# New m inside the assignment's last chunk, and the readout's first chunk group by group

## The chip, the cores and the metric

The kernel runs on one core of a Trainium2 chip. Its engines are TensorE (PE, matmuls), VectorE (DVE), ScalarE (ACT), GpSimd (POOL) and SyncE (SP, which here only issues transfers). The time is the device's, in microseconds, from the start to the end of one execution; the median of several runs is what is compared.

## What is computed

Two layers on an image `x` of 2 x 512 channels x 64 x 64. The first is a Mamba layer behind a group norm, with its residual; its result, called x1 here, lies in the chip's memory when the second begins. The change touches the second layer alone, a memory with 1024 rows `m` of 512 values:

```python
xf = jnp.transpose(x, (0, 2, 3, 1)).reshape(-1, c)
xn = _l2norm(xf)
mn = _l2norm(m)
score = xn @ mn.T
idx = jnp.argmax(score, axis=1)
counts = jax.ops.segment_sum(jnp.ones(xf.shape[0], dtype=xf.dtype), idx, num_segments=k)
esum = jax.ops.segment_sum(xf, idx, num_segments=k)
emean = esum / (counts[:, None] + EPS_MEAN)
new_m = m * MOVING_AVG_RATE + emean * (1.0 - MOVING_AVG_RATE)
soft = jax.nn.softmax(score, axis=1)
out = soft @ new_m
...
x = x + _L1_conv_ref(_gn(x), L1_conv_m)
```

So every token adds itself to the row of `m` that is nearest to it, the new `m` is known only when all 8192 tokens have done so, and only then can the softmax of each token be multiplied by it.

## The kernel before

The tokens go in 16 chunks of 512 (`NG`). The second layer runs in two blocks of code with a barrier of all engines between them: `assign` and `readout`. Each engine follows its own list of instructions in the order in which it is written, and waits on semaphores; nothing reorders them.

**assign**, for each chunk: PE turns the tokens, multiplies them with the normalised `m` (`sc_ps`), DVE takes the maximum and its index and makes one-hot rows (`oh`), ACT takes the exponential, DVE divides by its sum, PE turns the softmax (`turn_exp`, into `tr_ps`) and ACT copies it to `et`, which SP stores to `soft` in memory. POOL adds the one-hot rows to `keep.count`. The sums by row of `m` run one chunk behind: in eight groups of 128 rows (`KK`), PE multiplies one-hot rows by tokens (`sums`, 8 matmuls to one of two banks `sum_ps`), and DVE adds the bank to `keep.sums` (`add`). The sums of group k wait until the add of group k-2 has freed its bank. The last chunk's own sums stand alone at the end of the block.

**readout**: PE first adds up the counts over the 128 partitions (8 matmuls with a column of ones), DVE makes `share = 0.001 / (counts + 1e-6)` and `m = 0.999 m + share * sums`, group by group. Every operand of a precise matmul is split in two parts: ACT rounds it (`nm_hi`, `e_hi`), and DVE subtracts to get the rest (`nm_lo`, `e_lo`); `split_matmul` then takes three matmuls for each product (lines 71 to 73). For each chunk POOL loads the softmax (`et`, 2 MB) and x1 (1 MB) into one of two buffers, ACT and DVE split the chunk as a whole, PE runs 96 matmuls (4 output banks, one after the other, 8 groups and 3 products each), DVE adds x1 and SP stores the result. In the trace lines 1744 to 1758 are DVE's way to the new `m` and its low part, 1763 is `e_lo`, 1709 and 1714 are ACT's copies, 1686 and 1688 POOL's loads, 1723 the counts, 1532 the sums, 1625 the adds; names begin with `as_` for assign, `ro_` for readout, `l_` and `l1s_` for tiles kept across blocks.

Of the kernel before, what the change touches and what calls it, by code (L numbers as in the profile page):

```python
# [1318 lines left out]
def assign(nc, keep, d):  # L1319
# [6 lines left out]
    with ExitStack() as ctx:  # L1326
# [175 lines left out]
        def _(pe):  # L1502
# [65 lines left out]
            for k in range(KK):  # L1568
                sums(NG - 1, 1, k)
                if k == 0:  # L1570
                    turn_exp(NG - 1, TT - 1)

        @block.vector
        def _(dve):
# [73 lines left out]
def readout(nc, keep, d):

    with ExitStack() as ctx:  # L1650
        w = Place(nc, ctx, "ro")
# [8 lines left out]
        s_step = w.sem("step")  # L1660
        s_one = w.sem("ones_set")
        s_cnt = w.sem("counts_done")
        s_nm = w.sem("new_m_done")
        s_nh = w.sem("new_m_hi")
        s_nl = w.sem("new_m_lo")
# [10 lines left out]
        def chunks(eng, body):  # L1676

            with eng.Fori(0, NG // 2) as i:
                for u in range(2):
                    body(2 * i + u, u, i)  # L1680

        @block.gpsimd
        def _(pool):
# [35 lines left out]
        def _(pe):  # L1719
            pe.sem_inc(s_o, 2 * KC)  # L1720
            pe.wait_ge(s_one, 1)
            for k in range(KK):
                last = nc.tensor.matmul(o_ps[:, 0, 0, k:k + 1], keep.count[:, k * P:(k + 1) * P], ones[:],
                                        start=True, stop=True)
            last.then_inc(s_cnt, 1)
            pe.wait_ge(s_nl, KK)
# [14 lines left out]
        def _(dve):
            dve.sem_inc(s_r, 2 * KC)  # L1742
            dve.sem_inc(s_el, 2)  # L1743
            nc.vector.memset(ones[:], 1.0).then_inc(s_one, 1)
            nc.vector.tensor_scalar(keep.m[:], keep.m[:], RATE, None, ALU.mult).then_inc(s_step, 1)
            dve.wait_ge(s_cnt, 1)
            nc.vector.tensor_scalar(share[:], o_ps[:, 0, 0, 0:KK], MEAN_EPS, None, ALU.add).then_inc(s_step, 1)
            dve.wait_ge(s_step, 2)
            nc.vector.reciprocal(share[:], share[:]).then_inc(s_step, 1)
            dve.wait_ge(s_step, 3)  # L1750
            nc.vector.tensor_scalar(share[:], share[:], 1.0 - RATE, None, ALU.mult).then_inc(s_step, 1)
            dve.wait_ge(s_step, 4)
# [127 lines left out]
```

## Time and profile before

| | before |
|---|---|
| median of 3 runs | 4932.2 us (4929.79 to 4934.46) |
| the profiled execution | 4925.77 us, its span 4924.1 us |
| busy share of the span | PE 94%, DVE 84%, POOL 69%, ACT 60% |
| granted clock of PE, mean of the span | 0.979 |
| assignment's last sums end, on PE | near 4545.3 us |
| first readout matmul | 4565.12 us |

Times in the rows are counted from the start of the span. A granted clock of 1.00 is the full rate of PE, 0.50 the lower of its two levels. Matmul durations overlap their successors, so the pace is read from start to start.

### The profile page before, as it was taken

The page shows a single profiled execution, that of the slowest core. Times are in us where ns is not written, and L with a number is a line of the kernel's source. Part 1 is how long each engine was busy: PE and PEld are TensorE (multiplying, and loading weights), DVE is VectorE, ACT ScalarE, POOL GpSimd, SP SyncE. Part 2 cuts the span into 40 slices and gives each one's busy share as a digit, 9 for nine tenths or more (in the row PEclk, how much of TensorE's full clock was granted, in tenths as well). Part 3 has the DMA queues.
Part 4 walks back from the last instruction along what each step waited for, and adds up shares of the span by engine and source line. Part 5 has one row for each costly group of instructions (what it writes and reads, how often), then busy time and mean ns, then how long its engine had stood idle before and what let it go on. Part 6 is the DMA issues. An engine that isn't in the chain of part 4 may idle for free. (4 is left out here: it accounts for less than half of the span.)

```text
span 4924.1 us, 120048 instructions
## 1 busy us (share of the span) xinstructions
PE 4649.7 (94%) x47160; PEld 2945.8 (60%) x47160; DVE 4135.4 (84%) x4348; ACT 2971.5 (60%) x6008; POOL 3377.7 (69%) x1680
## 2 busy tenths in 40 slices
PE   4999999995899999999999999999999899999999
PEld 4666666663455555555555555555554688887787
DVE  7888898887999999999999999999997676776332
ACT  1666666665777767767777777777765454454111
POOL 0577776775999999999999999999997222222000
PEclk9999999997999999999999999999999999999999
DMA  5344334334223332333233323332332111111453
GB/s 201 120 154 150 141 134 150 142 145 163 85 77 96 96 97 79 96 97 96 79 96 99 98 84 96 95 98 79 96 98 76 44 76 77 77 77 75 190 201 139
DMA packets 191786, 538.37 MB, mean 109 GB/s; under 512 B 15824, under 2 KB 15840, under 8 KB 181840
## 3 DMA queue, kind: packets, MB, share of 16 engines
q1 hardware_dynamic: 185920, 480.31, 29.0%
q0 software_dynamic: 5104, 51.35, 2.7%
q8 instruction: 345, 5.65, 0.5%
q14 instruction: 129, 1.06, 0.1%
q10 hardware_dynamic: 288, 0.00, 0.0%
HBM read 329.22 MB, written 202.38 MB: 108 GB/s over the span
## 5 line engine op out<-in xcount | busy, mean ns | idle before, releaser
L975 POOL TENSOR_TENSOR sc_hc<-sc_hc,sc_c_rep 128x1024 f32<-128x1024 f32 x1024 | 2397.4, 2369 | 191.8 <-ACT sc_state L988 189.3
L1176 DVE TENSOR_TENSOR_SCAN sc_hc<-l_m,sc_state,sc_ring 128x512 f32<-128x512 f32 x2048 | 2432.0, 1259 | 32.5 <-PE sc_ring L1099 27.4
L1020 ACT ACTIVATE l_m<-l1s_v,l_neg_a 128x512 f32<-128x512 f32 x2048 | 1351.8, 707 | 2.5 <-issue 1.5
L1099 PEld LDWEIGHTS sc_ring<-sc_diag,l1s_iota 64*64 64x64 f32 x32768 | 890.6, 133 | 703.2 <-issue 703.2
L1099 PE MATMUL sc_ring<-sc_diag,l1s_iota 64*64 64x128 f32 x32768 | 1102.6, 275 | 8.0 <-DVE sc_hc L1176 5.7
L1109 PE MATMUL sc_y_ps<-sc_hc,sc_fold 128*64 128x512 f32 x4096 | 1008.4, 614 | 27.2 <-POOL sc_hc L975 20.9
L988 ACT ACTIVATE sc_state<-sc_hc 128x2 f32<-128x2 f32 x1024 | 206.0, 201 | 647.1 <-DVE sc_hc L1176 647.1
L851 PE MATMUL sc_o_ps<-l1s_et,l_sums 128*128 128x512 f32 x1024 | 560.6, 634 | 8.7 <-ACT l_count L841 8.7
L1431 POOL TENSOR_TENSOR l_count<-l_count,as_oh 128x1024 f32<-128x1024 f32 x64 | 182.4, 2851 | 506.9 <-DVE as_oh L1614 506.9
L1109 PEld LDWEIGHTS sc_y_ps<-sc_hc,sc_fold 128*64 128x64 f32 x4096 | 251.5, 137 | 415.9 <-issue 381.3
L71 PE MATMUL fr_mm<-fr_xn_hi,l0f_w_in_hi 128*128 128x512 f32 x1024 | 436.9, 427 | 26.3 <-DVE fr_delta L675 11.8
L381 POOL TENSOR_TENSOR fr_du<-fr_du,fr_r 128x512 f32<-128x512 f32 x120 | 168.7, 1406 | 384.1 <-ACT fr_du L452 382.9
L72 PE MATMUL fr_mm<-fr_xn_hi,l0f_w_in_lo 128*128 128x512 f32 x1024 | 411.5, 402 | 0.0
L73 PE MATMUL fr_mm<-fr_xn_lo,l0f_w_in_hi 128*128 128x512 f32 x1024 | 411.1, 401 | 0.0
L666 DVE SCALAR_TENSOR_TENSOR fr_acc<-fr_xr,l0f_conv_w,fr_acc 128x512 f32<-128x512 f32 x384 | 290.3, 756 | 13.7
L1004 ACT ACTIVATE sc_diag<-sc_fold,sc_b_col 128x64 f32<-128x64 f32 x960 | 298.7, 333 | 0.0
L71 PEld LDWEIGHTS fr_mm<-fr_xn_hi,l0f_w_in_hi 128*128 128x128 f32 x1024 | 198.4, 194 | 109.6 <-ACT fr_e L441 41.7
L72 PEld LDWEIGHTS fr_mm<-fr_xn_hi,l0f_w_in_lo 128*128 128x128 f32 x1024 | 197.0, 192 | 58.4 <-issue 14.0
L73 PEld LDWEIGHTS fr_mm<-fr_xn_lo,l0f_w_in_hi 128*128 128x128 f32 x1024 | 196.5, 192 | 47.8
L1714 ACT ACTIVATE ro_e_hi<-ro_et 128x4096 fp32r<-128x4096 f32 x16 | 58.0, 3628 | 264.1 <-PE ro_o_ps L73 259.5
L71 PE MATMUL ro_o_ps<-ro_e_hi,ro_nm_hi 128*128 128x512 f32 x512 | 201.6, 394 | 15.7 <-DVE ro_e_lo L1763 15.7
L1769 DVE TENSOR_TENSOR ro_x<-ro_x,ro_o_ps 128x512 f32<-128x512 f32 x64 | 43.9, 686 | 200.6 <-PE ro_o_ps L73 200.4
(172 smaller groups left out, 6518.4 us busy)
## 6 DMA issues: line engine op xcount, KB each, us to landing
sc_duz<-spill SPq DMA_DIRECT2D x128, 768.0 KB, 6.0
l1s_v<-spill SPq DMA_DIRECT2D x256, 256.0 KB, 3.9
spill<-fr_z SPq DMA_DIRECT2D x64, 512.0 KB, 2.8
spill<-fr_u SPq DMA_DIRECT2D x32, 1024.0 KB, 8.7
spill<-fr_du SPq DMA_DIRECT2D x32, 1024.0 KB, 4.3
spill<-fr_delta SPq DMA_DIRECT2D x32, 1024.0 KB, 6.4
sc_c_rep<-bc SPq DMA_DIRECT2D x128, 256.0 KB, 4.3
soft<-l1s_et SPq DMA_DIRECT2D x16, 2048.0 KB, 6.2
```

What stands on the lines that cost most here:

```text
L71: nc.tensor.matmul(out, lhs[0], rhs[0], start=start, stop=False)
L72: nc.tensor.matmul(out, lhs[1], rhs[0], start=False, stop=False)
L73: return nc.tensor.matmul(out, lhs[0], rhs[1], start=False, stop=stop)
L666: last = nc.vector.scalar_tensor_tensor(acc[:, m % 2, :], xr[:, slot, i:i + T], keep.conv_w[:, m, i:i + 1], acc[:, m % 2, :], ALU.mult, AL ...
L851: done = nc.tensor.matmul(o_ps[:], w_out[:, i, m * P:(m + 1) * P], yg[:, u, i, :], start=(i == 0), stop=(i == KD - 1))
L975: nc.gpsimd.tensor_tensor(hc[:, p], hc[:, p], c_rep[:, 2 * q:2 * q + 2, :], ALU.mult).then_inc(s_hp, 1)
L988: nc.scalar.activation(state[:, i, 2 * p:2 * p + 2], hc[:, p, :, T - 1], ACT.Copy).then_inc(s_st, 1)
L1004: nc.scalar.activation(diag[:, u, n, k, :], fold[:], ACT.Copy, scale=b_col[:, k, n:n + 1]).then_inc(s_diag, 1)
L1020: nc.scalar.activation(da[:, p % 4, r, :], delta[:, i % 2, p % 2, :], ACT.Exp, scale=keep.neg_a[:, c:c + 1]).then_inc(s_da, 1)
L1099: done = nc.tensor.matmul(to[:, :, k::4], dut[rows, i % 2, k, HALF * h:HALF * h + HALF], diag[rows, u, 4 * q + c:4 * q + 4:2, k, :], start ...
L1109: done = nc.tensor.matmul(y_ps[HALF * h:HALF * h + HALF, :], fold[:], hc[:, 2 * q + h, r, :], start=False, stop=(q == 3 and r == 1), skip_ ...
L1176: nc.vector.tensor_tensor_scan(hc[:, p, r, :], da[:, p % 4, r, :], ring[:, SLOT[at], r::2], state[:, i, 2 * p + r:2 * p + r + 1], ALU.mult ...
```

## The change

- `assign` gets the tiles `share` and `ones`. Behind its loop DVE sets `ones`, multiplies `m` by 0.999, and does the first four adds of the last chunk; then come `share` and the new `m` of groups 0 to 3, and from there on the new `m` of a group follows its add.
- PE runs the 8 count matmuls between the last chunk's third and fourth sums, into `tr_ps`.
- SP loads the first softmax chunk into buffer 0 of `et`, ahead of its last store. `et` is therefore kept through the readout, which had two buffers of its own.
- In the readout ACT and DVE split the new `m` and the first softmax chunk in eight pieces each, in turn, and PE runs the first chunk with the group as the outer loop and the four banks inside it. Chunk 1 stands ahead of the loop too; the loop has seven passes in place of eight.
- POOL asks for x1 of chunk 0, softmax chunk 1 and x1 of chunk 1 at once, and waits for all pieces of the first chunk before it goes into its loop.

```diff
@@ assign @@
+        share = w.sb("share", [P, KK])
+        ones = w.sb("ones", [P, 1])
...
             chunks(sp, main)
+            sp.wait_ge(st_e[0], 16 * NG // 2 + 16)
+            sp.dma_start(et[:, 0], d.soft[0]).then_inc(keep.e_loaded, 16)
             store(NG - 1, 1)
-            for u in range(2):
-                sp.wait_ge(st_e[u], 16 * NG // 2 + 16)
+            sp.wait_ge(st_e[1], 16 * NG // 2 + 16)
...
+            def count_all():
+                pe.wait_ge(s_step, 1)
+                pe.wait_ge(s_ct, TT * NG + TT + 1)
+                pe.wait_ge(s_et, 2 * TT * NG + 2 * TT)
+                for k in range(KK):
+                    last = nc.tensor.matmul(tr_ps[:, 0, k:k + 1], keep.count[:, k * P:(k + 1) * P], ones[:],
+                                            start=True, stop=True)
+                last.then_inc(s_cnt, 1)
...
                 if k == 0:
                     turn_exp(NG - 1, TT - 1)
+                if k == 2:
+                    count_all()
...
+            def shares():
+                dve.wait_ge(s_cnt, 1)
+                nc.vector.tensor_scalar(share[:], tr_ps[:, 0, 0:KK], MEAN_EPS, None, ALU.add).then_inc(s_step, 1)
...
+            def new_m(k):
+                dve.wait_ge(s_ad, KK * (NG - 1) + k + 1 + 2)
+                nc.vector.scalar_tensor_tensor(keep.m[:, k, :], keep.sums[:, k, :], share[:, k:k + 1], keep.m[:, k, :],
+                                               ALU.mult, ALU.add).then_inc(s_step, 1)
...
             chunks(dve, main)
+            nc.vector.memset(ones[:], 1.0).then_inc(s_step, 1)
+            nc.vector.tensor_scalar(keep.m[:], keep.m[:], RATE, None, ALU.mult).then_inc(s_step, 1)
             for k in range(KK):
                 add(NG - 1, k)
-            dve.wait_ge(s_ad, KK * NG + 2)
+                if k == 3:
+                    shares()
+                    for before in range(3):
+                        new_m(before)
+                if k >= 3:
+                    new_m(k)
+            dve.wait_ge(s_step, KK + 5)
@@ readout @@
-        et = w.sb("et", [P, 2, KK, T])
+        et = keep.et
...
         def chunks(eng, body):
-            with eng.Fori(0, NG // 2) as i:
+            body(1, 1, 0)
+            with eng.Fori(1, NG // 2) as i:
...
-            chunks(pool, body)
+            pool.dma_start(x1[:, 0], d.x1[0]).then_inc(s_x[0], 16)
+            pool.dma_start(et[:, 1], d.soft[1]).then_inc(s_e[1], 16)
+            pool.dma_start(x1[:, 1], d.x1[1]).then_inc(s_x[1], 16)
+            pool.wait_ge(s_nl, 2 * KK)
+            with pool.Fori(1, NG // 2) as i:
...
+            act.wait_ge(keep.e_loaded, 16)
             for k in range(KK):
-                act.wait_ge(s_nm, k + 1)
                 nc.scalar.activation(nm[0][:, k, :], keep.m[:, k, :], ACT.Copy).then_inc(s_nh, 1)
+                nc.scalar.activation(ep[0][:, 0, k, :], et[:, 0, k, :], ACT.Copy).then_inc(s_nh, 1)
...
+            for k in range(KK):
+                pe.wait_ge(s_nl, 2 * k + 2)
+                for m in range(KC):
+                    last = split_matmul(nc, o_ps[:, 0, m, :], [t[:, k, m * P:(m + 1) * P] for t in nm],
+                                        [t[:, 0, k, :] for t in ep], k == 0, k == KK - 1)
+                    if k == KK - 1:
+                        last.then_inc(s_o, 1)
             chunks(pe, body)
...
             for k in range(KK):
-                dve.wait_ge(s_nh, k + 1)
+                dve.wait_ge(s_nh, 2 * k + 1)
                 nc.vector.tensor_tensor(nm[1][:, k, :], keep.m[:, k, :], nm[0][:, k, :].bitcast(F32),
                                         ALU.subtract).then_inc(s_nl, 1)
+                dve.wait_ge(s_nh, 2 * k + 2)
+                nc.vector.tensor_tensor(ep[1][:, 0, k, :], et[:, 0, k, :], ep[0][:, 0, k, :].bitcast(F32),
+                                        ALU.subtract).then_inc(s_nl, 1)
...
-            split(0, 0)
@@ program @@
+                keep.et = w.sb("et", [P, 2, KK, T])
+                keep.e_loaded = w.sem("first_softmax_loaded")
```

DVE's instructions from the last softmax division of the assignment on, before (`l_sums` the running sums, `l_m` the memory, `xN` equal instructions in a row; the two branches are the way from one block to the next):

```order
L1621 TENSOR_SCALAR l1s_e<-l1s_e,as_er 128x1024
L1625 TENSOR_TENSOR l_sums<-l_sums,as_sum_ps 128x512 x8
L1326 UNCONDITIONAL_BRANCH
L1740 UNCONDITIONAL_BRANCH
L1744 MEMSET ro_ones 128x1
L1745 TENSOR_SCALAR l_m<-l_m 128x4096
L1747 TENSOR_SCALAR ro_share<-ro_o_ps 128x8
L1749 RECIPROCAL ro_share<-ro_share 128x8
L1751 TENSOR_SCALAR ro_share<-ro_share 128x8
L1754 SCALAR_TENSOR_TENSOR l_m<-l_sums,ro_share,l_m 128x512 x8
L1758 TENSOR_TENSOR ro_nm_lo<-l_m,ro_nm_hi 128x512 x8
L1763 TENSOR_TENSOR ro_e_lo<-ro_et,ro_e_hi 128x4096
```

The same place now, up to the fifth group (the pairs of groups 5 to 7 follow in the same way, and then the two branches):

```order
L1637 TENSOR_SCALAR l1s_e<-l1s_e,as_er 128x1024
L1673 MEMSET as_ones 128x1
L1674 TENSOR_SCALAR l_m<-l_m 128x4096
L1641 TENSOR_TENSOR l_sums<-l_sums,as_sum_ps 128x512 x4
L1659 TENSOR_SCALAR as_share<-as_tr_ps 128x8
L1661 RECIPROCAL as_share<-as_share 128x8
L1663 TENSOR_SCALAR as_share<-as_share 128x8
L1668 SCALAR_TENSOR_TENSOR l_m<-l_sums,as_share,l_m 128x512 x4
L1641 TENSOR_TENSOR l_sums<-l_sums,as_sum_ps 128x512
L1668 SCALAR_TENSOR_TENSOR l_m<-l_sums,as_share,l_m 128x512
```

All of the new `m` has moved from behind the branches to ahead of them, among the adds; behind them stand only the subtractions, `nm_lo` and `e_lo` in turn.

ACT from the last turned softmax of the assignment on, before, with the semaphores that each waits for:

```order
L1473 ACTIVATE l1s_et<-as_tr_ps 128x4x128 [waits as_softmax_transposed] x4
L1326 UNCONDITIONAL_BRANCH
L1705 UNCONDITIONAL_BRANCH [waits barrier_Pool_Activation_PE_DVE_SP_release]
L1709 ACTIVATE ro_nm_hi<-l_m 128x512 [waits ro_new_m_done] x8
L1678 UNCONDITIONAL_BRANCH
L1678 ISA
L1713 ISA [waits ro_softmax_loaded0]
L1714 ACTIVATE ro_e_hi<-ro_et 128x4096 [waits ro_out_summed]
```

And now:

```order
L1478 ACTIVATE l_et<-as_tr_ps 128x4x128 [waits as_softmax_transposed] x4
L1326 UNCONDITIONAL_BRANCH
L1744 UNCONDITIONAL_BRANCH [waits barrier_Pool_Activation_PE_DVE_SP_release]
L1749 ACTIVATE ro_nm_hi<-l_m 128x512 [waits l1_first_softmax_loaded]
L1750 ACTIVATE ro_e_hi<-l_et 128x512
```

ACT's first copy no longer waits for a new `m` but for the first softmax load, and the pieces of both alternate (eight of each).

POOL from its last count adds on, before (`ro_x` is x1, `ro_et` the softmax):

```order
L1431 TENSOR_TENSOR l_count<-l_count,as_oh 128x1024 [waits as_counted,as_onehot_done] x8
L1326 UNCONDITIONAL_BRANCH [waits as_counted]
L1682 UNCONDITIONAL_BRANCH [waits barrier_Pool_Activation_PE_DVE_SP_gather]
L1678 UNCONDITIONAL_BRANCH
L1678 ISA
L1686 ISA [waits ro_e_lo_done]
L1686 DMA ro_et<-soft 128x4096
L1687 ISA
L1688 ISA [waits ro_out_stored0]
L1688 DMA ro_x<-x 128x2048
```

And now:

```order
L1436 TENSOR_TENSOR l_count<-l_count,as_oh 128x1024 [waits as_counted,as_onehot_done] x8
L1326 UNCONDITIONAL_BRANCH [waits as_counted]
L1715 UNCONDITIONAL_BRANCH [waits barrier_Pool_Activation_PE_DVE_SP_gather]
L1723 DMA ro_x<-x 128x2048
L1724 DMA l_et<-soft 128x4096
L1725 DMA ro_x<-x 128x2048
L1727 UNCONDITIONAL_BRANCH [waits ro_new_m_and_first_e_lo]
L1727 ISA
L1719 ISA [waits ro_e_lo_done]
L1719 DMA l_et<-soft 128x4096
```

The first load of softmax is gone from here, the one of chunk 1 stands second, and the load of chunk 2 comes behind the wait for the pieces.

## Rows read from the trace of the kernel before

**Rows 1.** The page: busy us, share of the span and instructions of each engine.

```profile
PE 4649.7 (94%) x47160; PEld 2945.8 (60%) x47160; DVE 4135.4 (84%) x4348; ACT 2971.5 (60%) x6008; POOL 3377.7 (69%) x1680
```

**Rows 2.** Windows, PE, readout: stretch, us, busy us (matmuls), granted clock, DMA share, GB/s.

```profile
4568.60:4918.60 350.00, 349.95 (x1529) 1.00 0.44 170
```

**Rows 3.** Timeline, PE: start, us, line, op, tiles, xcount, [idle before <-releaser].

```profile
4544.90 0.40 PE L1532 MATMUL as_sum_ps<-as_xt_lo,as_oh 128*128 128x512 f32 x1
4546.89 2.52 PE L1723 MATMUL ro_o_ps<-ro_ones,l_count 128*128 128x1 f32 x16 [1.60 <-DVE ro_ones L1744]
4565.12 0.79 PE L71 MATMUL ro_o_ps<-ro_e_hi,ro_nm_hi 128*128 128x512 f32 x1 [15.72 <-DVE ro_e_lo L1763]
```

**Rows 4.** Timeline, DVE, around the seam of the two blocks.

```profile
4529.35 1.72 DVE L1621 TENSOR_SCALAR l1s_e<-l1s_e,as_er 128x1024 f32<-128x1024 f32 x1
4530.99 0.67 DVE L1625 TENSOR_TENSOR l_sums<-l_sums,as_sum_ps 128x512 f32<-128x512 f32 x1
4534.13 0.69 DVE L1625 TENSOR_TENSOR l_sums<-l_sums,as_sum_ps 128x512 f32<-128x512 f32 x1 [2.46 <-PE as_sum_ps L1532]
...
4545.33 0.69 DVE L1625 TENSOR_TENSOR l_sums<-l_sums,as_sum_ps 128x512 f32<-128x512 f32 x1 [1.18 <-PE as_sum_ps L1532]
...
4546.78 2.29 DVE L1745 TENSOR_SCALAR l_m<-l_m 128x4096 f32<-128x4096 f32 x1
4549.45 0.17 DVE L1747 TENSOR_SCALAR ro_share<-ro_o_ps 128x8 f32<-128x8 f32 x1 [0.37 <-PE ro_o_ps L1723]
...
4550.09 5.39 DVE L1754 SCALAR_TENSOR_TENSOR l_m<-l_sums,ro_share,l_m 128x512 f32<-128x512 f32 x8
4555.40 4.90 DVE L1758 TENSOR_TENSOR ro_nm_lo<-l_m,ro_nm_hi 128x512 fp32r<-128x512 f32 x8
4560.57 4.42 DVE L1763 TENSOR_TENSOR ro_e_lo<-ro_et,ro_e_hi 128x4096 fp32r<-128x4096 f32 x1 [0.27 <-ACT ro_e_hi L1714]
```

**Rows 5.** Timeline, ACT, the readout's start.

```profile
4550.88 5.27 ACT L1709 ACTIVATE ro_nm_hi<-l_m 128x512 fp32r<-128x512 f32 x8 [17.98 <-DVE l_m L1754]
4556.92 3.62 ACT L1714 ACTIVATE ro_e_hi<-ro_et 128x4096 fp32r<-128x4096 f32 x1 [0.78 <-DMA ro_et<-soft]
4564.30 3.62 ACT L1714 ACTIVATE ro_e_hi<-ro_et 128x4096 fp32r<-128x4096 f32 x1 [3.76 <-DMA ro_et<-soft]
```

**Rows 6.** Timeline, POOL: the last count add and two loads.

```profile
4528.12 2.39 POOL L1431 TENSOR_TENSOR l_count<-l_count,as_oh 128x1024 f32<-128x1024 f32 x1 [7.67 <-DVE as_oh L1614]
4547.38 1.81 POOL L1686 DMA_DIRECT2D ro_et<-soft  x1 [16.87 <-DVEq L1743]
...
4549.71 0.53 POOL L1686 DMA_DIRECT2D ro_et<-soft  x1
```

**Rows 7.** Windows, PE, short stretches (columns as in Rows 2).

```profile
4545.30:4548.00 2.70, 1.11 (x10) 1.00 0.00 0
...
4548.00:4549.00 1.00, 1.00 (x7) 0.54 0.00 0
...
3866.00:3868.50 2.50, 2.50 (x11) 0.50 0.03 7
...
4565.20:4568.50 3.30, 3.30 (x8) 0.50 0.61 149
```

**Rows 8.** Timeline, DVE, its entry into the assignment's block.

```profile
3841.15 3.47 DVE L1575 MEMSET l_sums<- 128x4096 f32 x1 [1.40 <-PEq L81]
```

**Rows 9.** Timeline, SP, the last store of the softmax.

```profile
4532.93 0.33 SPq L1406 DMA_DIRECT2D soft<-l1s_et  x1
```

**Rows 10.** The page, DMA issues: engine, op, xcount, KB each, us to landing.

```profile
soft<-l1s_et SPq DMA_DIRECT2D x16, 2048.0 KB, 6.2
```

**Rows 11.** Timeline, PE, two idle times in the assignment.

```profile
3865.73 1.97 PE L1522 MATMUL as_tr_ps<-keep_ident,l1s_e 128*128 128x128 f32 x8 [4.07 <-DVE l1s_e L1621]
...
4143.76 1.06 PE L1509 MATMUL as_tr_ps<-keep_ident,l1s_v 128*128 128x128 f32 x8 [0.34 <-ACT l1s_et L1473]
```

**Rows 12.** Windows: stretch, us, PE, PEld, DVE, ACT, POOL busy, clock, DMA share, GB/s.

```profile
4550.00:4565.00 15.00, 0.00 (x0) 0.00 (x0) 14.68 (x18) 9.36 (x10) 0.76 (x2) 0.50 0.96 399
```

More of the change, by code:

```diff
@@ L1346, in assign @@
         sum_ps = w.ps("sum_ps", [P, 2, T])
+        share = w.sb("share", [P, KK])
+        ones = w.sb("ones", [P, 1])
+        s_step = w.sem("new_m_step")
+        s_cnt = w.sem("counts_done")
         s_x = keep.x_loaded
@@ L1652, in readout @@
         nm = [w.sb("nm_hi", [P, KK, DIM], F32R), w.sb("nm_lo", [P, KK, DIM], F32R)]
-        share = w.sb("share", [P, KK])
-        ones = w.sb("ones", [P, 1])
-        et = w.sb("et", [P, 2, KK, T])
+        et = keep.et
         ep = [w.sb("e_hi", [P, 2, KK, T], F32R), w.sb("e_lo", [P, 2, KK, T], F32R)]
@@ L1658, in readout @@
         o_ps = w.ps("o_ps", [P, 2, KC, T])
[L1660 to L1665, printed above, removed]
+        s_nh = w.sem("new_m_and_first_e_hi")
+        s_nl = w.sem("new_m_and_first_e_lo")
         s_e = [w.sem(f"softmax_loaded{i}") for i in range(2)]
@@ L1688, in body @@
                 pool.dma_start(x1[:, u], d.x1[g]).then_inc(s_x[u], 16)
-            chunks(pool, body)
+            pool.dma_start(x1[:, 0], d.x1[0]).then_inc(s_x[0], 16)
[3 more added lines that the diff above has]
+            with pool.Fori(1, NG // 2) as i:
+                for u in range(2):
+                    body(2 * i + u, u, i)
         @block.sync
@@ L1706, in _ @@
         def _(act):
+            act.sem_inc(s_eh, 1)
+            act.wait_ge(keep.e_loaded, 16)
             for k in range(KK):
-                act.wait_ge(s_nm, k + 1)
                 nc.scalar.activation(nm[0][:, k, :], keep.m[:, k, :], ACT.Copy).then_inc(s_nh, 1)
+                nc.scalar.activation(ep[0][:, 0, k, :], et[:, 0, k, :], ACT.Copy).then_inc(s_nh, 1)
             def body(g, u, i):
-                act.wait_ge(s_e[u], 16 * i + 16)
+                act.wait_ge(s_e[u], 16 * i + 16 * u)
                 act.wait_ge(s_o, KC * g + KC)
@@ L1720, in _ @@
             pe.sem_inc(s_o, 2 * KC)
[L1721 to L1726, printed above, removed]
             def body(g, u, i):
@@ L1742, in _ @@
             dve.sem_inc(s_r, 2 * KC)
[L1743 to L1752, printed above, removed]
+            dve.sem_inc(s_el, 3)
             for k in range(KK):
-                nc.vector.scalar_tensor_tensor(keep.m[:, k, :], keep.sums[:, k, :], share[:, k:k + 1], keep.m[:, k, :],
-                                               ALU.mult, ALU.add).then_inc(s_nm, 1)
-            for k in range(KK):
-                dve.wait_ge(s_nh, k + 1)
+                dve.wait_ge(s_nh, 2 * k + 1)
                 nc.vector.tensor_tensor(nm[1][:, k, :], keep.m[:, k, :], nm[0][:, k, :].bitcast(F32),
+                                        ALU.subtract).then_inc(s_nl, 1)
+                dve.wait_ge(s_nh, 2 * k + 2)
+                nc.vector.tensor_tensor(ep[1][:, 0, k, :], et[:, 0, k, :], ep[0][:, 0, k, :].bitcast(F32),
                                         ALU.subtract).then_inc(s_nl, 1)
@@ L1827, in program @@
                     keep.v = w.sb("v", [P, KC, T])
-                    keep.et = w.sb("et", [P, 2, KK, T])
                     keep.e = w.sb("e", [P, 2, KM])
```

5 lines of the change are left out of this document (added).

## The prediction

> **What bounds the kernel now.** I read the page's busy times first [rows 1]: TensorE (PE) is busy 94% of the span, so only time in which PE stands still is to be had. Then the readout as one stretch [rows 2]: from 4568.6 to 4918.6 us PE is busy for 349.95 of 350.00 us, in 1529 of the readout's 1536 matmuls, 0.229 us each. So whatever moves PE's first readout matmul forward moves the end by as much, as long as the second chunk is in time. Then PE around the seam between the two blocks [rows 3]: the last matmul of the assignment's sums starts at 4544.90, the counts run for 2.52 us after 1.60 us of idle, and the readout's first matmul comes only at 4565.12, after 15.72 us of idle. VectorE's (DVE) rows [rows 4] say what fills this: the last add ends at 4546.02; behind the block's barrier come m times 0.999 at 4546.78, share at 4549.45, new m until 4555.48, its low part until 4560.30, the low part of the softmax chunk until 4564.99. The barrier costs DVE 0.76 us. ScalarE (ACT) [rows 5] waits 17.98 us for new m and then 0.78 us for the softmax transfer, which GpSimd (POOL) issued at 4547.38 [rows 6]. From the readout's first instruction to its first long matmul: 4565.12 - 4546.78 = 18.34 us, all on the path.
>
> **The change part by part.**
>
> *Counts.* The 8 count matmuls (16 records) move between the third and the fourth of the last sums, so PE now runs them in line: 10 of the records took 1.11 us at full clock [rows 7], so 16 take 1.8; all 16 took 2.52 us in before, the end of them at a low clock [rows 3, 7]. I take 1.9, bounds 1.8 and 2.5. Their waits cost nothing: the last count add on POOL ended at 4530.51 [rows 6], and ones is set when DVE leaves the softmax at 4531.07.
>
> *m times 0.999* (2.29 us [rows 4]) now stands ahead of the first add, from 4531.07 to 4533.36. DVE was idle there for 2.46 us [rows 4]. The first add slips from 4530.99 to about 4533.3, and the sums of k=2, which need its buffer, start near 4534.1 instead of 4533.9: 0.2 us.
>
> *Adds, share, new m.* I put DVE and PE side by side. One set of sums takes 1.87 us (six of them from the add at 4534.13 to that at 4545.33 [rows 4]). Sums k=2 end at 4535.9, the counts at 4537.8, sums k=3 at 4539.65. Add 3 (0.69) ends at 4540.35; share takes 0.64 (4549.45 to 4550.09), to 4541.0; the four first new m, 0.67 each (8 took 5.39 [rows 4]), end at 4543.7. Add 4 comes only then, though its sums were ready at 4541.5, so sums k=6 wait for its buffer until 4544.4, where PE was ready at 4543.4: 1.0 us lost. Sums k=6 end at 4546.3, k=7 at 4548.15; DVE's pairs of an add and a new m keep up; the last add ends at 4548.9, the last new m at 4549.7, with bounds 4549.2 (counts 1.8, steps that overlap) and 4550.6 (counts 2.5, some 0.3 of waiting from step to step). Before, DVE was done at 4546.02: the tail grows by 3.7 us, 3.2 to 4.6. I take **3.9**, for the hand-overs between engines that the list leaves out.
>
> *The barrier* stays: 0.76. The other entry of DVE into a block, that into the assignment, has 1.40 us of idle [rows 8], so up to 0.64 more.
>
> *First softmax chunk.* SP now asks for it ahead of the last store, in a wait for the even buffer's store, which was issued a whole chunk earlier. Even if it stood behind the last store (issued at 4532.93 [rows 9], 6.2 us to landing [rows 10]), it would land by 4532.9 + 6.2 + 9.5 = 4548.6 (the first load on POOL took from 4547.38 to ACT's start at 4556.92 [rows 5, 6]), ahead of the readout. It costs nothing, and what is queued behind it on SP, the last store, was not due earlier.
>
> *The readout's start.* ACT rounds new m of group 0 (0.66: 8 took 5.27 [rows 5]) and softmax group 0 (the same size, taken alike), DVE subtracts behind each (0.61: 8 took 4.90 [rows 4]). PE can start 0.66 + 0.66 + 0.61 + some 0.15 of handing over = 2.1 us after the entry (bounds 1.9 and 2.6), instead of 18.34: **16.25 us less**. Group after group then comes every 1.2 to 1.3 us, while PE needs 12 matmuls, 2.7 us, for each: PE sets the pace, not the pieces. The four banks of the output are now filled in turn rather than one after the other; nothing in the even pace of [rows 2] shows a price of changing banks, so I count none.
>
> *Clock.* Before, the readout's first matmuls ran at the lower of the two levels (1.2 GHz, granted clock 0.50 [rows 7]) from 4565.12 to about 4568.6, which costs half of it, 1.7. In the changed kernel PE idles from 4548.15 to about 4552.7, some 4.5 us. Elsewhere in this trace an idle of 4.07 us [rows 11] was followed by such a stretch (0.50 from 3866.0 to 3868.5 [rows 7]). So that cost stays, 1.3 to 1.7; the end is 1.7 better if the clock doesn't fall. I take 0. The Trainium skill, "TensorE: Matmul & The Clock Gate", section "HAM oscillation — how this bites in real kernels", has it that matmuls behind such a gap start cold; by that rule nothing is gained here either, and the trace agrees (0.50 behind 4.07 us).
>
> *Second chunk.* POOL asks for x1 of chunk 0 first and then for softmax chunk 1, both at the readout's entry. Before, the second softmax load was issued at 4549.71 and released ACT at 4564.30, after 14.6 us in which the core moved 399 GB/s [rows 5, 6, 12]. Now it is second of three, behind 1 MB instead of 3: flowing from about 4553.4, with 3.1 to 4.2 MB at 0.4 MB/us it lands at 4561 to 4564, at worst 14.6 us after an issue near 4552.9: 4567.5. Then ACT 3.62 and DVE 4.42 [rows 4, 5]: 4575.6 at the latest. PE finishes chunk 0 near 4552.7 + 96 x 0.229 + 1.6 = 4576.3. In time, by 0.7 to 7 us.
>
> *Sum.* 16.25 - 3.9 = **12.35 us less**, rounded to 12.4. The profiled execution took 4925.77 us (its span 4924.1 and 1.7 around it) and would take 4913.4; the median of the runs shown is 4932.2, 6.4 above it, and becomes **4919.8**. That is 0.25%; about 0.2%, 9.9 us, is what a measurement of this kernel can tell from no change.
>
> **The rivals.**
>
> *The tail eats more.* The count matmuls are thin work; before, the clock fell in the midst of them (0.54 from 4548 on [rows 7]). If it falls in the tail, the sums behind run at half rate for some 3.4 us, 1.7 lost; with counts at 2.5 (0.6) and an entry of 1.40 instead of 0.76 (0.64), the gain is 12.4 - 2.9 = 9.5: 4922.7, within the bound. For it: the low rows at the counts. Against it: half of that stretch was plain idle, where sums run now. 0.16.
>
> *Softmax chunk 1 is late.* If its load is held back by x1 and the loads behind it, say 3 us past the worst case, PE stops for 2.3 us: 4922.1; at 6 us, 4925.1. For it: the 14.6 us. Against it: that load had 3 MB ahead of it. 0.06, half of it within 0.2%.
>
> *Entering the loop costs PE.* The loop's first pass used to begin under the 15.72 us of idle; now PE comes to it at full pace out of straight code. In the assignment PE goes into and out of two loops like this, and its idle there, 0.34 us in the row shown [rows 11], is put down to ACT; so I count nothing. A price is bounded by DVE's 1.40 at a block's entry [rows 8]: gain 11.0, 4921.2. The Trainium skill has a rule for it in "Runtime: NRT & Kernel Launch", section "Instruction fetch mechanics": a taken branch to code that isn't at hand stops the engine until it is fetched; the rows of PE don't show that. 0.06.
>
> *Slower: pieces too slow, clock low all through chunk 0.* If a pair of pieces took over 5.1 us instead of 1.3, PE would stop in each group even at the low clock, which might then not rise. 96 matmuls at 0.43 are 41.3 us instead of 22.0 plus 1.7: 17.6 us lost, net 5.2 slower, 4937.4. It decides only where a pair takes four times what its rows say. 0.04.
>
> **How the numbers follow.** Forecast 0.68, rivals 0.16, 0.06, 0.06 and 0.04. Faster by over 0.2%: 0.68 + 0.06 + half of 0.06 = 0.77; within 0.2%: 0.16 + 0.03 = 0.19; slower 0.04. Best end: the clock stays up (1.7) and the tail is at its lower bound (0.7), gain 14.8, 4917.4; the three runs reach 2.4 below their median, of which I add 1.4: 4916. Worst end that is kept: a gain of 7.6 (the tail's rival and 1.9 of waiting for chunk 1), 4924.6, and with the same 1.4, 4926.
>
> **What would show it.** Right: PE's idle ahead of its first readout matmul is 4 to 5 us instead of 15.72; new m stands among the last adds, and the last of them ends 3 to 5 us after 4546.02; PE idles about 1 us ahead of sums k=6; ACT's first readout copy comes within 1 us of the barrier; PE has no idle between the first chunk and the second. Wrong: PE idle inside chunk 0 or ahead of chunk 1, a stretch of low clock among the sums, or ACT waiting for the first softmax load.

## The result, and the profile after

| | before | changed |
|---|---|---|
| median, us | 4929.32 (8 runs, 4919.51 to 4934.46) | 4911.78 (8 runs, 4905.5 to 4914.89) |
| profiled execution, us (its span) | 4925.77 (4924.1) | 4914.89 (4913.2) |
| ratio | | 0.9964, 95% interval 0.9954 to 0.9974 |

Faster by 17.5 us between the medians; the interval is 12.8 to 22.7 us. Forecast were 12.4 us and 4919.8; 4911.78 lies below the range (4916 to 4926). The side was right, the size too small. The forecast time stood on 4932.2, the median of three runs; over eight runs it is 4929.32, so 2.9 of the 8.0 us by which the forecast missed lie in that base.

The page's busy line of the changed kernel answers to [rows 1] and gives PE a share of 95% instead of 94:

```profile
PE 4647.9 (95%) x47160; PEld 2948.7 (60%) x47160; DVE 4132.6 (84%) x4355; ACT 2970.8 (60%) x6015; POOL 3374.0 (69%) x1679
```

The stages ahead of the seam end some us earlier or later from one execution to the next, in every kernel here (between 4522.8 and 4536.4 us). So I count from a point that all kernels have, the end of the assignment's last division on DVE: 4529.35 + 1.72 = 4531.07 before [rows 4], 4533.49 + 1.72 = 4535.21 now. From there to the end of the span it was 4924.1 - 4531.07 = 393.03 us, and is 4913.2 - 4535.21 = **377.99: 15.04 us less**. That lies within the interval; the other 2.5 us between the medians are less than the stages ahead vary, and no step below rests on them.

DVE's timeline of the changed kernel (columns as in [rows 4]):

```profile
3844.93 3.47 DVE L1591 MEMSET l_sums<- 128x4096 f32 x1 [1.40 <-PEq L81]
...
4533.49 1.72 DVE L1637 TENSOR_SCALAR l1s_e<-l1s_e,as_er 128x1024 f32<-128x1024 f32 x1
4535.14 2.29 DVE L1674 TENSOR_SCALAR l_m<-l_m 128x4096 f32<-128x4096 f32 x1
...
4544.55 0.16 DVE L1659 TENSOR_SCALAR as_share<-as_tr_ps 128x8 f32<-128x8 f32 x1
...
4552.69 0.69 DVE L1641 TENSOR_TENSOR l_sums<-l_sums,as_sum_ps 128x512 f32<-128x512 f32 x1 [0.39 <-PE as_sum_ps L1537]
4553.41 0.75 DVE L1668 SCALAR_TENSOR_TENSOR l_m<-l_sums,as_share,l_m 128x512 f32<-128x512 f32 x1
4555.40 0.69 DVE L1788 TENSOR_TENSOR ro_nm_lo<-l_m,ro_nm_hi 128x512 fp32r<-128x512 f32 x1 [1.24 <-ACT ro_nm_hi L1749]
4556.01 0.68 DVE L1791 TENSOR_TENSOR ro_e_lo<-l_et,ro_e_hi 128x512 fp32r<-128x512 f32 x1
...
4570.09 4.43 DVE L1796 TENSOR_TENSOR ro_e_lo<-l_et,ro_e_hi 128x4096 fp32r<-128x4096 f32 x1 [4.96 <-ACT ro_e_hi L1755]
```

DVE's work of the assignment ends at 4554.16, 18.95 us behind the division; before, its last add ended 14.95 behind it. The first subtraction follows 1.24 us later, behind the barrier and ACT's first copy.

ACT's timeline of the changed kernel, which answers to [rows 5]:

```profile
4554.74 0.63 ACT L1749 ACTIVATE ro_nm_hi<-l_m 128x512 fp32r<-128x512 f32 x1 [17.70 <-PEq L1326]
4555.28 0.61 ACT L1750 ACTIVATE ro_e_hi<-l_et 128x512 fp32r<-128x512 f32 x1
...
4566.43 3.63 ACT L1755 ACTIVATE ro_e_hi<-l_et 128x4096 fp32r<-128x4096 f32 x1 [3.25 <-DMA l_et<-soft]
```

ACT's first copy is released by the block's entry, not by the softmax load. Chunk 1 is the one that waits for its load, 3.25 us, and DVE is done with it at 4570.09 + 4.43 = 4574.52.

PE's timeline of the changed kernel, which answers to [rows 3] (last row: chunk 1's first matmul):

```profile
4540.10 1.84 PE L1573 MATMUL as_tr_ps<-as_ones,l_count 128*128 128x1 f32 x16
...
4548.67 0.47 PE L1537 MATMUL as_sum_ps<-as_xt_hi,as_oh 128*128 128x512 f32 x1 [1.03 <-DVE l_sums L1641]
...
4556.75 0.80 PE L71 MATMUL ro_o_ps<-ro_e_hi,ro_nm_hi 128*128 128x512 f32 x1 [4.10 <-DVE ro_e_lo L1791]
4558.20 0.63 PE L71 MATMUL ro_o_ps<-ro_e_hi,ro_nm_hi 128*128 128x512 f32 x1
4559.48 0.63 PE L71 MATMUL ro_o_ps<-ro_e_hi,ro_nm_hi 128*128 128x512 f32 x1
...
4581.28 0.39 PE L71 MATMUL ro_o_ps<-ro_e_hi,ro_nm_hi 128*128 128x512 f32 x1
```

The readout's first matmul comes 4556.75 - 4535.21 = 21.54 us behind the division; before it was 4565.12 - 4531.07 = 34.05. **So the seam gained 12.51 us**, against 12.35 forecast, and the other 2.5 us came inside the readout, where none was forecast.

PE's windows of the changed kernel (columns as in [rows 2]), the last of which stands beside [rows 2]:

```profile
4540.10:4542.00 1.90, 1.90 (x18) 1.00 0.96 414
4542.00:4553.00 11.00, 9.62 (x40) 1.00 0.06 24
4553.00:4556.00 3.00, 0.00 (x0) 0.93 0.00 0
4556.00:4560.00 4.00, 3.25 (x8) 0.50 0.89 328
4560.00:4562.00 2.00, 2.00 (x6) 0.50 0.98 410
4560.00:4900.00 340.00, 340.00 (x1497) 1.00 0.46 184
```

The clock was high through counts and sums and nearly all of the idle stretch, and stood at 0.50 from the readout's first matmuls on. Between chunk 1's first matmul and the last, 1439 steps by the records' starts, a matmul took 226.7 ns; before, 228.9.

| from the division, us | before | changed | gained |
|---|---|---|---|
| to the readout's first matmul | 34.05 | 21.54 | 12.51 |
| low clock in chunk 0 (its time less 96 matmuls at the even pace) | 23.67 - 21.97 = 1.7 | 24.53 - 21.76 = 2.8 | -1.1 |
| 1536 matmuls at the even pace | 351.6 | 348.2 | 3.4 |
| last matmul's start to the end | 5.93 | 5.75 | 0.2 |
| sum | | | 15.0 |

Open were, then: what the parts of the change are worth at the seam, why the readout's matmuls run faster, and what the clock's fall costs.

### The profile page after: what moved, and what is told of

It is laid out like the page before. It is cut to its first block and busy times, and to the rows that moved or that the text cites. A ratio compares the mean times of both kernels' runs of the same rounds, so it can differ in the third digit from the quotient of the medians.

```text
span 4913.2 us, 120041 instructions
## 1 busy us (share of the span) xinstructions
PE 4647.9 (95%) x47160; PEld 2948.7 (60%) x47160; DVE 4132.6 (84%) x4355; ACT 2970.8 (60%) x6015; POOL 3374.0 (69%) x1679
## 5 line engine op out<-in xcount | busy, mean ns | idle before, releaser
L851 PE MATMUL sc_o_ps<-l_et,l_sums 128*128 128x512 f32 x1024 | 559.5, 633 | 10.0 <-ACT l_count L841 10.0
L851 PEld LDWEIGHTS sc_o_ps<-l_et,l_sums 128*128 128x128 f32 x1024 | 158.1, 191 | 89.5 <-issue 75.8
L71 PE MATMUL as_sc_ps<-l1s_mt_hi,as_v_hi 128*128 128x512 f32 x512 | 207.5, 405 | 2.8 <-issue 2.3
L1755 ACT ACTIVATE ro_e_hi<-l_et 128x4096 fp32r<-128x4096 f32 x15 | 54.5, 3632 | 250.3 <-PE ro_o_ps L73 247.1
```

The lines of the kernel that those rows point to most:

```text
L71: nc.tensor.matmul(out, lhs[0], rhs[0], start=start, stop=False)
L851: done = nc.tensor.matmul(o_ps[:], w_out[:, i, m * P:(m + 1) * P], yg[:, u, i, :], start=(i == 0), stop=(i == KD - 1))
```

## The experiments

Times of one run are given as they are; by themselves they can't tell a few us, for the reason above, so I read the stretch from the division to the end (393.03 before, 377.99 changed) and name its pieces.

**The parts at the seam.** First the early load alone undone: POOL asks for the first softmax chunk at the readout's entry.

```diff
             chunks(sp, main)
+            store(NG - 1, 1)
             sp.wait_ge(st_e[0], 16 * NG // 2 + 16)
-            sp.dma_start(et[:, 0], d.soft[0]).then_inc(keep.e_loaded, 16)
-            store(NG - 1, 1)
             sp.wait_ge(st_e[1], 16 * NG // 2 + 16)
...
+            pool.dma_start(et[:, 0], d.soft[0]).then_inc(keep.e_loaded, 16)
             pool.dma_start(x1[:, 0], d.x1[0]).then_inc(s_x[0], 16)
```

> The changed kernel with one part undone: the first softmax chunk is loaded by POOL as its first transfer of the readout instead of by SP in the assignment. If the early load is worth what the prediction's steps imply: ACT's first copy waits for the load, 9.4 us from an issue some 0.6 us behind the barrier, so PE's first readout matmul comes some 9 us later (idle about 13 us instead of 4.1) and the end with it. Rival (the load is hidden anyway, since x1 and chunk 1 set the start): no change of more than 1 us.

One run took 4916.42 us. From the division to the end 385.84, so 7.85 lost. ACT's timeline of this kernel:

```profile
4557.08 0.63 ACT L1749 ACTIVATE ro_nm_hi<-l_m 128x512 fp32r<-128x512 f32 x1 [26.39 <-DMA l_et<-soft]
```

PE's timeline of the same kernel:

```profile
4559.09 0.79 PE L71 MATMUL ro_o_ps<-ro_e_hi,ro_nm_hi 128*128 128x512 f32 x1 [12.78 <-DVE ro_e_lo L1791]
```

Now ACT waits for the load and PE for 12.78 us instead of 4.10. The load is needed early.

Next the pieces alone undone: new `m` is split in eight, then the chunk whole, and PE waits for all of it.

```diff
                 nc.scalar.activation(nm[0][:, k, :], keep.m[:, k, :], ACT.Copy).then_inc(s_nh, 1)
-                nc.scalar.activation(ep[0][:, 0, k, :], et[:, 0, k, :], ACT.Copy).then_inc(s_nh, 1)
+            nc.scalar.activation(ep[0][:, 0], et[:, 0], ACT.Copy).then_inc(s_nh, KK)
...
-                pe.wait_ge(s_nl, 2 * k + 2)
+                pe.wait_ge(s_nl, 2 * KK)
...
```

> The changed kernel with its third part undone: the first softmax chunk is rounded and subtracted as a whole, behind the eight pieces of new m, and PE waits for all of it. By the rows of the changed kernel: ACT's eight copies at 0.52 us and the whole chunk at 3.63, then DVE's 4.42, so the first readout matmul comes 12.4 us behind the entry instead of 2.1, at +32 us from the last softmax division instead of +21.54; the end some 10 us later. Rival (the pieces only move work that the next chunk waits for): under 3 us later at the end.

4921.56 us; 388.27 from the division to the end, 10.3 lost. DVE's timeline of this kernel:

```profile
4559.05 4.43 DVE L1791 TENSOR_TENSOR ro_e_lo<-l_et,ro_e_hi 128x4096 fp32r<-128x4096 f32 x1 [2.32 <-ACT ro_e_hi L1750]
```

PE stands still for 14.46 us until this row ends. So undoing either part alone costs 7.85 and 10.3 us (8.7 and 10.4 by the first matmul, 30.23 and 31.90 behind the division), together more than the 12.5 of the seam: each needs the other, since either wait alone holds PE.

Third, the part that gives the change its name, undone: counts, `m` times 0.999, share and new `m` go back into the readout, behind the barrier; load and pieces stay, and DVE makes new `m` one group ahead of its split.

```diff
             chunks(dve, main)
-            nc.vector.memset(ones[:], 1.0).then_inc(s_step, 1)
-            nc.vector.tensor_scalar(keep.m[:], keep.m[:], RATE, None, ALU.mult).then_inc(s_step, 1)
             for k in range(KK):
                 add(NG - 1, k)
-                if k == 3:
-                    shares()
...
-            dve.wait_ge(s_step, KK + 5)
+            dve.wait_ge(s_ad, KK * NG + 2)
```

> The changed kernel with another part undone: the counts, m times 0.999, share and new m stand in the readout again, while the early load, the pieces and the group order stay; DVE makes new m of a group one group ahead of its subtractions. Counted from the end of the assignment's last softmax division on DVE (where the changed kernel has its first readout matmul at +21.54 us, before at +34.05). Theory S (the pieces and the early load carry the gain, and the early new m gives back in the tail what it takes from the readout): last add at +14.95 again, barrier 0.6 to 0.8, counts and share 3.3, one new m 0.75, one copy 0.6, one subtraction 0.65 behind it: first readout matmul at +21.0 to +21.6, as in the changed kernel. Theory N (the early new m is a gain of its own, its 8.2 us of DVE work hidden in the tail for 3.2): some 5 us later, +26.5.

4913.55 us; 377.86 from the division to the end, against 377.99. DVE's timeline of this kernel:

```profile
4548.31 0.69 DVE L1625 TENSOR_TENSOR l_sums<-l_sums,as_sum_ps 128x512 f32<-128x512 f32 x1 [1.18 <-PE as_sum_ps L1532]
4549.75 2.29 DVE L1770 TENSOR_SCALAR l_m<-l_m 128x4096 f32<-128x4096 f32 x1
...
4553.27 1.41 DVE L1761 SCALAR_TENSOR_TENSOR l_m<-l_sums,ro_share,l_m 128x512 f32<-128x512 f32 x2
4554.72 0.69 DVE L1786 TENSOR_TENSOR ro_nm_lo<-l_m,ro_nm_hi 128x512 fp32r<-128x512 f32 x1
```

The last add ends 14.96 us behind the division again, 4.0 ahead of where the assignment ended on DVE in the changed kernel, and m, share and the first new `m` then take as much again: PE's first matmul comes 21.42 behind the division, against 21.54. **Making new m early buys nothing**: what it saves behind the barrier it costs ahead of it. The 12.5 us at the seam come from the early load and from working group by group.

**The pace of the readout.** The change takes `share` (32 bytes in each partition) and `ones` (4, with a place of 32) out of the readout, where they lay ahead of the softmax tiles. Tiles lie one behind another as they are allocated, so `e_hi` and `e_lo` now begin 64 bytes earlier: by the sizes at a multiple of 128 bytes, before at one plus 64. First this alone, in the kernel before:

```diff
-        share = w.sb("share", [P, KK])
-        ones = w.sb("ones", [P, 1])
         et = w.sb("et", [P, 2, KK, T])
...
         x1 = w.sb("x1", [P, 2, KC, T])
+        share = w.sb("share", [P, KK])
+        ones = w.sb("ones", [P, 1])
```

> The kernel before, with its tiles share and ones allocated behind x1 instead of ahead of et, so that e_hi and e_lo begin at a multiple of 128 bytes in each partition (122112) and no longer 64 bytes past one (122176); no instruction is changed. Theory P (the place of the moving operand sets the pace): the readout's matmuls come every 226.7 ns as in the changed kernel, instead of 228.9, and from the first readout matmul to the end it takes 1536 x 2.2 ns = 3.4 us less, 355.6 instead of 359.0 us. Theory Q (the pace came with the new order of code in the readout, or with that execution): it stays at 228.9 ns. The idle of 15.7 us ahead of the readout stays under both.

One run took 4924.74 us, one of the kernel before beside it 4920.65, which tells nothing in single runs. The trace does: 226.7 ns in each matmul and 389.44 us from the division to the end, 3.6 less than before, with the first matmul at the same 34.05. PE's window of the even stretch in the kernel before (columns as in [rows 2]):

```profile
4600.00:4900.00 300.00, 300.00 (x1312) 1.00 0.47 182
```

And in the kernel with `share` and `ones` moved:

```profile
4600.00:4900.00 300.00, 300.00 (x1325) 1.00 0.46 187
```

The same busy time at the same clock holds 13 matmuls more. The order of the banks and the loads are as before here; so the pace comes from where the tiles lie.

Then the other way round, 64 bytes put back into the changed kernel, ahead of `e_hi`:

```diff
         et = keep.et
+        pad = w.sb("pad", [P, 16])
         ep = [w.sb("e_hi", [P, 2, KK, T], F32R), w.sb("e_lo", [P, 2, KK, T], F32R)]
```

> The changed kernel, with 64 unused bytes ahead of e_hi, which puts e_hi and e_lo back at 64 bytes past a multiple of 128, as before. Theory P: 228.9 ns per readout matmul instead of 226.7, 3.4 us lost between the first readout matmul and the end. Theory Q: 226.7 ns.

4912.65 us; 388.24 from the division to the end. Slower as expected, but by far more: 233.3 ns, not 228.9. PE's window of this kernel:

```profile
4600.00:4900.00 300.00, 300.00 (x1288) 1.00 0.44 174
```

A third place, 32 bytes, and with it the sums of the assignment: their weights `oh` begin 32 bytes behind a multiple of 128, their moving tile `xt` at one, and they run at 233.4 ns; 96 bytes ahead of `oh` bring it to one as well.

```diff
         idxf = w.sb("idxf", [P, TT])
+        pad = w.sb("pad", [P, 24])
         oh = w.sb("oh", [P, 2, TT, KM], F32R)
...
         et = keep.et
+        pad = w.sb("pad", [P, 8])
```

> Two places in two stages of the changed kernel: 32 unused bytes ahead of e_hi in the readout, and 96 unused bytes ahead of the one-hot tile oh in the assignment, which moves oh from 32 bytes past a multiple of 128 onto one. Theory P: readout matmuls slow to about 233 ns (the pace of the sums, whose oh lies 32 past, and of the front's projections, whose moving tiles lie 96 past), 10 us lost there; the sums quicken from 233.3 ns to about 226.7, 1024 of them, up to 6.8 us won in the assignment, 0.42 us per chunk. Theory Q: neither pace changes.

4923.48 us. The readout went to 233.3 ns, the sums to 227.1, and the assignment (from DVE's first memset to the division) from 4535.21 - 3844.93 = 690.28 us to 685.38.

Whether the moving tile's place decides alone, or both, two kernels tell: both operands of the readout 64 bytes on, and the weights alone.

```diff
+        pad = w.sb("pad", [P, 16])
         nm = [w.sb("nm_hi", [P, KK, DIM], F32R), w.sb("nm_lo", [P, KK, DIM], F32R)]
```

> The changed kernel with 64 unused bytes ahead of nm_hi, so that weights (nm_hi, nm_lo) and moving tiles (e_hi, e_lo) all lie 64 bytes past a multiple of 128. It asks what told 228.9 ns (the kernel before, moving tiles 64 past, weights at 56576 and 72960) from 233.3 (the trial with moving tiles 64 past, weights at 89344 and 105728). If operands that lie alike cost less: below 233.3. If any operand off a multiple of 128 costs the same: 233.3.

For the weights alone a second one brings the softmax tiles to a multiple of 128 again:

```diff
+        pad = w.sb("pad", [P, 16])
         nm = [w.sb("nm_hi", [P, KK, DIM], F32R), w.sb("nm_lo", [P, KK, DIM], F32R)]
         et = keep.et
+        pad_e = w.sb("pad_e", [P, 16])
```

> The changed kernel with the weights alone 64 bytes past a multiple of 128 and the moving tiles on one. If the place of the weights counts as that of the moving tiles does (in the sums it was the weights, oh, that were off): 229 to 233 ns per readout matmul. If only the moving tile counts: 226.7.

4908.23 and 4918.61 us; 378.05 and 381.49 from the division to the end. PE's window with both moved:

```profile
4600.00:4900.00 300.00, 300.00 (x1325) 1.00 0.45 176
```

And with the weights alone moved:

```profile
4600.00:4900.00 300.00, 300.00 (x1312) 1.00 0.45 178
```

| matmuls | weights begin at | moving operand begins at (bytes past a multiple of 128) | ns each |
|---|---|---|---|
| readout, changed; moved `share` | 0 | 0 | 226.7 |
| readout, both moved | 64 | 64 | 226.7 |
| readout, before | 0 | 64 | 228.9 |
| readout, weights moved | 64 | 0 | 228.9 |
| readout, 64 put back | 0 | 64 | 233.3 |
| readout, 32 | 0 | 32 | 233.3 |
| sums, as they were | 32 | 0 | 233.4 |
| sums, `oh` moved | 0 | 0 | 227.1 |

Where both lie alike, the readout's pace is 226.7 ns (in all nine traces with 0 and 0, and in the one with 64 and 64); where they don't, it is slower, and the sums go the same way. So that the moving tile alone sets it, with which I began, is wrong. Whether it is 228.9 or 233.3 isn't settled: the kernel before and the one with 64 bytes put back stand alike in this table. But 228.9 looks like a mix of the other two: one step of 233.3 and two of 226.7 have that mean, and the steps from a matmul of line 71, 72 and 73 to the next are 229.2, 231.7 and 225.8 ns before, and 225.8, 229.2 and 231.7 with the weights moved, while in the other readouts they are alike within 1 ns. Why one product in three should be slow, no run shows.

All pairs that differ brought to one place, the front block's projections included, in the changed kernel:

```diff
+        pad = w.sb("pad", [P, 24])
         u = w.sb("u", [P, KD, T])
...
+        pad = w.sb("pad", [P, 24])
         oh = w.sb("oh", [P, 2, TT, KM], F32R)
...
+                pad = w.sb("pad", [P, 8])
                 keep.w_xp = w.sb("w_xp", [P, KD, P])
```

> The changed kernel with unused bytes in three places (32 ahead of w_xp and 96 ahead of u in the first stage, 96 ahead of oh in the assignment), so that the operands of the projections and of the sums begin at multiples of 128 bytes too; no instruction is changed. Theory P: the front's projections come every 226.7 ns instead of 233.3 and the sums likewise (227.9 with oh alone moved); the sums give 1024 x 5.6 ns = 5.7 us; the front's 3072 projection matmuls give up to 3072 x 6.6 ns = 20 us where PE sets its pace, less where it waits for others. In all 10 to 25 us less than the changed kernel, 25 to 40 less than before. Rival: the front is bound by another engine and gives nothing: 5 to 6 us less than the changed kernel.

4905.91 us (4 runs) against 4927.97 of before beside it, ratio 0.9945, 0.9925 to 0.9964. The front's matmuls went from 233.3 to 227.5 ns, but the front block took 1092.0 us from its first instruction to its last, within the 1082 to 1095 of the other executions: PE's pace doesn't set its time, as the rival had it. The sums came to 227.0, and the assignment to 685.52 us.

**The clock.** Here PE gets matmuls to do in the gap, whose results go unread: three behind the last sums and four at the readout's entry (two records each).

```diff
                 if k == 2:
                     count_all()
+            for _ in range(3):
+                nc.tensor.matmul(tr_ps[:, 1, :], keep.ident[:], keep.count[:, 0:T], start=True, stop=True)
...
+            for _ in range(4):
+                nc.tensor.matmul(o_ps[:, 1, 0, :], keep.ident[:], keep.count[:, 0:T], start=True, stop=True)
             for k in range(KK):
```

> The changed kernel with seven matmuls added whose results nobody reads, three behind the last sums and four at the readout's entry, where PE stands idle for 4.1 us. If the low clock behind that idle is what makes the first chunk take 24.53 us instead of 96 x 0.2267 = 21.76: the granted clock stays at 1.00 into the readout, the first chunk takes 21.8 us, and from the last softmax division to the end it is 2.8 us less (375.2 instead of 377.99). Rival (the first chunk is slow because its pieces come late or because it changes banks every three matmuls): it still takes 24 us or more.

4915.72 us; 377.64 from the division to the end. PE's timeline of this kernel, the two added groups:

```profile
4553.64 2.74 PE L1589 MATMUL as_tr_ps<-l_count,keep_ident 128*128 128x512 f32 x6
...
4556.83 3.67 PE L1776 MATMUL ro_o_ps<-l_count,keep_ident 128*128 128x512 f32 x8 [0.45 <-PEq L1326]
```

The clock stayed at 1.00 and chunk 0 took 22.21 us instead of 24.53, but the added work was too long: it held the first matmul back by 2.0 us (23.57 behind the division).

So shorter, one and two, and with `oh` moved as above:

```diff
+        pad = w.sb("pad", [P, 24])
         oh = w.sb("oh", [P, 2, TT, KM], F32R)
...
+            nc.tensor.matmul(tr_ps[:, 1, :], keep.ident[:], keep.count[:, 0:T], start=True, stop=True)
...
+            for _ in range(2):
+                nc.tensor.matmul(o_ps[:, 1, 0, :], keep.ident[:], keep.count[:, 0:T], start=True, stop=True)
```

> The changed kernel with the one-hot tile at a multiple of 128 bytes, and with PE kept busy across the seam by one added matmul behind the last sums and two at the readout's entry (their results go unread), short enough not to hold back the barrier or the first piece, as the seven of the earlier trial did by 2 us. Expected: the assignment takes 683 us instead of 688, the clock stays at 1.00, the first readout matmul comes at +21.4 to +21.9 us from the last softmax division and the first chunk takes about 22.2 us instead of 24.53, so from that division to the end 375.5 instead of 378. In all 6 to 7 us less than the changed kernel. Rival: the clock falls over the second of idle that the barrier leaves, and only the 5 us of the sums remain.

Beside it ran the changed kernel unaltered.

> The changed kernel itself again, unaltered, timed beside the others on the same chip, to have its gain with more runs. By the trace from the last softmax division to the end it is 15.0 us; by the first eight runs 17.5 between medians. If the trace holds what the change does, the ratio comes nearer 0.9969 than 0.9964, and the stages ahead of the division differ without order between executions.

4905.79 us (6 runs, 4894.74 to 4910.5), ratio to before 0.9949, 0.9935 to 0.9963; the changed kernel 4906.98 (6 runs), 0.9957, 0.9945 to 0.997. The intervals overlap, so the times don't show a gain on the changed kernel. Nor did the changed kernel's gain come nearer to the traced 15.0 us, as expected: between these medians it is 21.3, while its second trace has 377.99 us from the division to the end and 24.53 in chunk 0, as the first. So that stretch repeats, and what the medians show beyond 15.0, no run explains. The trace of the kernel with the added matmuls does show a gain on the changed kernel, in both places. PE's windows of this kernel at the readout's start:

```profile
4553.00:4556.00 3.00, 2.89 (x8) 1.00 0.37 90
4556.00:4560.00 4.00, 4.00 (x19) 1.00 1.06 449
```

DVE's timeline of the same kernel, start and end of the assignment:

```profile
3848.49 3.47 DVE L1593 MEMSET l_sums<- 128x4096 f32 x1 [1.40 <-PEq L81]
...
4531.88 1.72 DVE L1639 TENSOR_SCALAR l1s_e<-l1s_e,as_er 128x1024 f32<-128x1024 f32 x1
```

The clock doesn't fall at the seam; chunk 0 takes 21.87 us, and from the division to the end 375.20: **2.8 us less** than in the changed kernel, 2.7 of it in chunk 0 and 0.1 ahead of it, where the sums are quicker. The assignment takes 4533.60 - 3848.49 = 685.11 us, 5.2 less. That is 8.0 us by the stages that were altered, while the medians lie 1.2 apart.

But the fall doesn't cost 2.8 us each time. Less 96 matmuls at the kernel's own pace, chunk 0 lost 2.8 us in both traces of the changed kernel, 2.3 with all operands placed and 1.65 (24.05 - 22.40) with 32 bytes ahead of `e_hi`, each behind a gap of 4.1 us. Against the kernel with all operands placed (24.07 us in chunk 0, 377.40 to the end), the added matmuls gain 2.2 us. PE's timeline of the kernel with 32 bytes:

```profile
4556.09 0.50 PE L71 MATMUL ro_o_ps<-ro_e_hi,ro_nm_hi 128*128 128x512 f32 x1 [4.11 <-DVE ro_e_lo L1793]
...
4557.54 0.63 PE L73 MATMUL ro_o_ps<-ro_e_lo,ro_nm_hi 128*128 128x512 f32 x1
```

There the first four matmuls behind the gap still ran at full clock, and the clock was at 0.50 only from 4557.1 to 4560.6.

## Why the prediction was right and wrong

- **What bounds**: "only time in which PE stands still is to be had". Wrong in this: the pace of a busy PE could be had too, 3.4 us of it, with no instruction changed.
- **Counts**: taken 1.9, measured 1.84. **Tail**: taken 3.9, measured 18.95 - 14.95 = 4.0, with 1.03 us of idle ahead of the sums k=6 where about 1.0 was forecast. **Barrier**: taken 0.76; ACT starts 0.58 behind the last new `m`. **Readout's start**: 2.1 taken, 4556.75 - 4554.74 = 2.01. **PE's idle**: 4 to 5 foretold, 4.10 measured. Together 12.51 against 12.35.
- **First softmax chunk**: "costs nothing" held; ACT's first copy doesn't wait for it.
- **Second chunk**: in time by 4581.28 - 4574.52 = 6.8 us, at the upper end of the 0.7 to 7 forecast, 0.8 of it because chunk 0 ended later than assumed.
- **Clock**: "that cost stays, 1.3 to 1.7". Right that the clock falls, mis-sized in the term: 2.8 instead of 1.7. The low stretch covered some 3.5 us of matmuls before and some 5.6 now (4556.75 to about 4562.4), half of which is lost either way; why it is longer here, no run settles. In the other kernels with a gap chunk 0 lost between 1.65 and 2.8 us, and not by the gap's length: 2.7 behind 14.46 us of idle, 1.7 behind 15.72. The rule of the Trainium skill, "TensorE: Matmul & The Clock Gate", section "HAM oscillation — how this bites in real kernels", that matmuls behind such a gap start cold, agrees with the windows of the changed kernel (0.50 behind 4.10 us). With 32 bytes ahead of `e_hi` the first four behind 4.11 us weren't cold, and there the measurement decides.
- **The step that failed** is one behind the sum that got no price: "whatever moves PE's first readout matmul forward moves the end by as much", that is, that the rest of the readout stays as long as it was, 0.229 us each. It got shorter by 2.5 us: 3.4 from the pace and 0.2 at the end, less 1.1 of clock. "Nothing in the even pace of [rows 2] shows a price of changing banks, so I count none" holds: with the clock up, chunk 0, which changes banks every three matmuls, took 21.87 us, and 96 matmuls at the even pace are 21.76; but the two small tiles that the diff moves into `assign` stood in that same diff, and the prediction priced their instructions, not their bytes.
- **Rivals**: none came. The tail grew by 4.0 at full clock (1.00 from 4540.10 to 4553.00, where the sums end); chunk 1 was in time (4574.52 against 4581.28); the pass from chunk 0 to chunk 1 and into the loop shows no idle of PE; a pair of pieces took 1.2 us, not 5.1.
- **The size**: 15.0 traced against 12.4. The forecast for this stretch was 2.6 us short; the medians lie another 2.5 us further apart than the traces (6.2 in the second measurement), which no run here assigns to a step. With the 2.9 us of the base these make the 8.0 us between 4919.8 and 4911.78.

## What to carry to other kernels

When a change moves or removes a small tile, work out where every tile behind it now begins, and compare the places of the two operands of each matmul that PE is bound by: here it cost or gained 1 to 3% of that stage with no instruction changed. When the work that a change moves is wanted by the same engine in the same chain, undo it alone: here the move in the change's name bought nothing, and the early load and the work in pieces all of the gain at the seam. And where a gap makes the clock fall, a few unread matmuls in it can give back what the low clock costs, if they end before the work is ready: here 2.2 to 2.8 us by the traces.

## What was not expected of the hardware

The same matmul, 128x512 fp32r at a granted clock of 1.00 and back to back, took 226.7, 228.9 or 233.3 ns, by where its operands begin; 1536 of them make 10.2 us between the ends. The Trainium skill, "TensorE: Matmul & The Clock Gate", section "Wait — 56ns, not 53.3ns?", gives 215.7 ns from start to start at full clock and 426.7 while cold for 512 columns. The second agrees: three matmuls from 4558.20 to 4559.48 are 427 ns each. The first wasn't reached here; 226.7 was the best of any placement tried, and the measurement decides. What sets 228.9 against 233.3, and whether the weights' load has a part in it, no run here shows.
